# Neighbouring attentions of a four-layer transformer as one pipeline each, with a normalisation moved into its steps

**Profile.** The page is one execution under the profiler, slowest core; times in us unless marked ns, Lnnn a source line. Parts: engine busy times, 40 slices in busy tenths (PEclk is TensorE's granted clock), DMA queues, the critical chain, the costliest instruction groups (busy, mean ns, idle before and its releaser), DMA issues. The chain is left out here.

```text
span 5613.3 us, 286641 instructions
## 1 busy us (share of the span) xinstructions
PE 4269.2 (76%) x120935; PEld 3390.4 (60%) x120944; DVE 3162.7 (56%) x11206; ACT 1923.5 (34%) x5305; POOL 2217.1 (39%) x4133
## 2 busy tenths in 40 slices
PE   6989975254899877734799898618886988858987
PEld 5877753132566667722577786415555877747866
DVE  3545569532344577779554455573333656765556
ACT  3544421011343333323454453102223543325632
POOL 3434420176333466610233442007883436643310
PEclk9989987555899766666899999759997989979999
DMA  3000001333100111100000001203431000000001
GB/s 83 4 6 18 18 20 43 71 63 57 27 0 0 21 27 27 27 12 0 2 0 1 20 19 31 49 13 77 79 66 35 0 5 19 17 7 2 0 2 30
DMA packets 379914, 139.90 MB, mean 25 GB/s; under 512 B 216118, under 2 KB 372870, under 8 KB 379430
## 3 DMA queue, kind: packets, MB, share of 16 engines
q1 hardware_dynamic: 344822, 107.59, 8.2%
q0 software_dynamic: 34816, 28.34, 3.6%
HBM read 91.45 MB, written 43.85 MB: 24 GB/s over the span
## 5 line engine op out<-in xcount | busy, mean ns | idle before, releaser
L855 DVE TENSOR_REDUCE rowmax<-ps 128x16 f32<-128x1024 f32 x512 | 627.1, 1225 | 795.1 <-PE ps L541 795.1
L559 PE MATMUL ps<-qT,kblock 32*64 32x64 f32 x36864 | 982.0, 235 | 34.1 <-issue 27.8
L559 PEld LDWEIGHTS ps<-qT,kblock 32*64 32x64 f32 x36864 | 812.6, 140 | 82.2 <-issue 33.7
L423 POOL TENSOR_TENSOR vareps<-meanvar,eps 128x1 f32<-128x1 f32 x576 | 109.6, 190 | 1824.7 <-DVE negmean L834 1824.7
L541 PE MATMUL ps<-kblock,qT 32*64 32x128 f32 x16384 | 824.7, 304 | 7.4 <-issue 6.7
L583 PE MATMUL ps<-v,probT 64*64 64x64 f32 x36864 | 800.4, 234 | 11.0 <-ACT probT L759 4.4
L583 PEld LDWEIGHTS ps<-v,probT 64*64 64x64 f32 x36864 | 717.0, 147 | 111.6 <-issue 107.5
L759 ACT ACTIVATE probT<-ps 128x1024 f32<-128x1024 f32 x512 | 524.5, 1024 | 735.7 <-PE ps L570 735.0
L460 POOL TENSOR_TENSOR kblock<-kT,key_scale 128x512 f32<-128x512 f32 x576 | 603.2, 1047 | 86.0 <-ACT kT L739 60.3
L541 PEld LDWEIGHTS ps<-kblock,qT 32*64 32x64 f32 x16384 | 498.0, 142 | 145.0 <-issue 116.7
L642 PE MATMUL ps<-consts,xn 128*128 128x128 f32 x576 | 193.4, 336 | 373.2 <-ACT xn L744 158.5
(11 more groups left out here) (324 smaller groups left out, 9224.2 us busy)
## 6 DMA issues: line engine op xcount, KB each, us to landing
ctxT<-in_ctxT SPq DMA_DIRECT2D x256, 64.0 KB, 1.8
held<-in_g_w SPq DMA_DIRECT2D x16, 836.0 KB
ctxT<-in_ctxT SPq DMA_DIRECT2D x256, 32.0 KB, 1.8
table<-prob SPq DMA_DIRECT2D x32, 256.0 KB, 2.4
x_dram<-x_res SPq DMA_DIRECT2D x32, 256.0 KB, 2.3
x_res<-x_dram SPq DMA_DIRECT2D x16, 512.0 KB, 7.3
x_res<-in_x SPq DMA_DIRECT2D x8, 512.0 KB, 7.2
x_res<-in_e_w SPq DMA_DIRECT2D x64, 64.0 KB, 1.8
```

The source lines that it names most:

```text
L559: mm = nc.tensor.matmul(out, k.kblock[rows, buf, h, S * b:S * b + S], k.qT[rows, buf, S * b:S * b + S], start=not softmax or (first and h ...
L855: nc.vector.tensor_reduce(spread, heads, AX.X, ALU.max).then_inc(k.max_raw, 1)
```

**Starting point.**

| what | before |
|---|---|
| median of three runs | 5614.79 us |
| profiled execution, own time | 5615.16 us |
| its span | 5613.3 us |
| PE busy | 4269.2 us (76%) |
| DVE busy | 3162.7 us (56%) |
| GpSimd (POOL) busy | 2217.1 us (39%) |
| ScalarE (ACT) busy | 1923.5 us (34%) |
| mean granted TensorE clock | 0.847 |

**Computes.**

```python
x = x + _L0_attn_ref(_layernorm(x), ...)
x = x + _L0_xattn_ref(_layernorm(x), ctx_1024, ...)
x = x + _L0_ffn_ref(_layernorm(x), ...)
x = x + _L1_attn_ref(_layernorm(x), ...)
x = x + _L1_xattn_ref(ctx_1024, _layernorm(x), ...)
x = x + _L1_ffn_ref(_layernorm(x), ...)
x = x + _L2_attn_ref(_layernorm(x), ...)
x = x + _L2_xattn_ref(_layernorm(x), ctx_1024, ...)
x = x + _L2_ffn_ref(_layernorm(x), ...)
x = x + _L3_attn_ref(_layernorm(x), ...)
x = x + _L3_xattn_ref(_layernorm(x), ctx_1024, ctx_1024, mask, ...)
x = x + _L3_ffn_ref(_layernorm(x), ...)
# an attention, as in _L1_xattn_ref
q, k, v = decoded @ Wq.T + bq, encoded @ Wk.T + bk, encoded @ Wv.T + bv   # 16 heads of 8
qk = einsum('bhqd,bhkd->bhqk', q, k); qk = where(isnan(qk), -inf, qk)
attn = softmax(qk); attn = where(isnan(attn), 0, attn); v = where(isnan(v), 0, v)
z = einsum('bhqk,bhkd->bhqd', attn, v).reshape(B, Sq, D)                  # heads not moved back
return layer_norm(z + decoded) * gamma + beta
# _L3_xattn_ref has no softmax: mix of where(mask, -inf, score), then layer_norm(residual + o)
# _L3_ffn_ref normalises its input once more, attends, and ends with a mixture of 8 experts
```

**Change tried.** Four chains replace nine separate attentions. In a chain, tile number `it` runs over 128 tiles (192 in the last chain), and each part of a step looks up which attention its tile belongs to; so at a border the last tiles of one attention and the first of the next are in the same steps, and each attention keeps semaphores of its own. Only between chains are semaphores cleared and engines joined. `prenorm_pass` is gone: in the chain the normalisation for L3_ffn's tile is done two steps ahead (statistics) and one step ahead (the product) of the step that starts it, with the power on GpSimd. In L1_xattn the guard is done one step later than before, ahead of the row maximum in DVE's order; the mix, the store and load of z and the closing norm are one step later too, and its depth is 12.

```diff
+CHAINS = [["L0_attn", "L0_xattn"], ["L1_attn", "L1_xattn"], ["L2_attn", "L2_xattn"], ["L3_attn", "L3_xattn", "L3_ffn"]]
...
+PRENORM = 2
 
 
 def depth_of(name):
 
-    return {"L1_xattn": 11, "L3_xattn": 10}.get(name, 8)
+    return {"L1_xattn": 12, "L3_xattn": 10}.get(name, 8)
+
+
+def mix_back(name):
+
+    return 6 if name == "L1_xattn" else 5
 
 
 def post_back(name):
 
-    return {"L1_xattn": 8, "L3_xattn": 7}[name]
+    return {"L1_xattn": 9, "L3_xattn": 7}[name]
 
 
...
+class Part:
+
+
+    def __init__(self, name, did, tile):
+        self.name, self.did, self.tile = name, did, tile
+        self.a = ATTENTIONS.index(name)
+        self.softmax = name != "L3_xattn"
+        self.projects = name != "L1_xattn"
+        self.cross = name in CROSS
+        self.added = name in MASK_ROWS or name == "L1_attn"
+
+    def columns(self):
+
+        return bass.ds(self.tile * P, P)
+
+
+class Chain:
+
+
+    def __init__(self, names):
+        self.names, self.steady, self.total = names, None, TILES * len(names)
+
+    def semaphores(self, k, new):
+
+        self.yv_psum, self.front_psum = new("yv_psum"), new("front_psum")
+        self.did = [{signal: new(f"{signal}_{name}") for signal in signals(name)} for name in self.names]
+
+    def stage(self, it, back):
+
+        if self.steady is not None:
+            return self.steady
+        return (it - back) // TILES if 0 <= it - back < self.total else None
+
+    def part(self, it, back):
+
+        s = self.stage(it, back)
+        return None if s is None else Part(self.names[s], self.did[s], it - back - TILES * s)
+
+    def name(self, it, back):
+
+        if self.steady is not None:
+            return self.names[self.steady]
+        return self.names[max(0, min(len(self.names) - 1, (it - back) // TILES))]
+
+    def mixing(self, it):
+
+        for back in (5, 6):
+            part = self.part(it, back)
+            if part is not None and mix_back(part.name) == back:
+                return part, back
+        return None, None
+
+    def normed(self, it, later):
+
+        for name in POST_NORM:
+            back = post_back(name) + later
+            part = self.part(it, back)
+            if part is not None and part.name == name:
+                return part, back
+        return None, None
+
+    def prenormed(self, it, back):
+
+        part = self.part(it, back)
+        return part if part is not None and part.name == "L3_ffn" else None
+
+    def fronts(self, it):
+
+        if self.steady is not None:
+            return it
+        return min(self.total + (1 if self.names[-1] == "L3_xattn" else 3), it)
+
+    def run(self, eng, step, depth=None):
+
+        at = 0
+        for s, name in enumerate(self.names):
+            lead = depth or max(depth_of(n) for n in self.names[max(0, s - 1):s + 1])
+            first = -(-(TILES * s + lead) // NB)
+            ahead = PRENORM if "L3_ffn" in self.names[s:s + 2] else 0
+            last = (TILES * (s + 1) - ahead) // NB
+            for it in range(at, NB * first):
+                step(it, it % NB)
+            self.steady = s
+            with eng.Fori(first, last) as group:
+                for u in range(NB):
+                    step(NB * group + u, u)
+            self.steady = None
+            at = NB * last
+        for it in range(at, self.total + (depth or depth_of(self.names[-1])) - 1):
+            step(it, it % NB)
+
+
+def after(eng, c, signal, it, back, each=1):
+
+    if c.steady is None and it < back:
+        return
+    s = c.steady if c.steady is not None else min(len(c.names) - 1, (it - back) // TILES)
+    if signal in c.did[s]:
+        count = it - back - TILES * s + 1
+        eng.wait_ge(c.did[s][signal], each * (count if c.steady is not None else min(TILES, count)))
+
...
+        early = c.prenormed(it, -PRENORM)
+        if early is not None:
+            buf = (par + PRENORM) % NB
+            after(pool, c, "pre_mv_done", it, -PRENORM)
+            nc.gpsimd.tensor_tensor(k.pre[:, buf, 2:3], k.pre[:, buf, 1:2], k.eps[:, 0:1],
+                                    ALU.add).then_inc(early.did["pre_var_done"], 1)
+            after(pool, c, "pre_var_done", it, -PRENORM)
+            nc.gpsimd.tensor_tensor(k.pre[:, buf, 3:4], k.pre[:, buf, 2:3], k.half_power[:, 0:1],
+                                    ALU.pow).then_inc(early.did["pre_rstd_done"], 1)
...
+        if mixes is not None:
+            after(pe, c, "exp_done", it, mb)
+            after(pe, c, "v_done", it, mb)
+            if not mixes.projects or not mixes.softmax:
+                after(pe, c, "on_done", it, mb + 1)
...
+        early = c.prenormed(it, 1 - PRENORM)
+        if early is not None:
+            buf = (par + PRENORM - 1) % NB
+            after(dve, c, "pre_rstd_done", it, 1 - PRENORM)
+            nc.vector.tensor_scalar(k.held[:, early.columns()], k.x[:, early.columns()], k.pre[:, buf, 0:1],
+                                    k.pre[:, buf, 3:4], ALU.subtract, ALU.mult).then_inc(early.did["pre_held"], 1)
...
+        early = c.prenormed(it, -PRENORM)
+        if early is not None:
+            buf = (par + PRENORM) % NB
+            after(dve, c, "pre_held", it, 0)
+            nc.vector.bn_stats(k.pre_stats[:, buf, :], k.x[:, early.columns()]).then_inc(early.did["pre_mv_part"], 1)
+            after(dve, c, "pre_mv_part", it, -PRENORM)
+            nc.vector.memset(k.pause[:, 2:3], 0.0)
+            nc.vector.bn_aggr(k.pre[:, buf, 0:2], k.pre_stats[:, buf, :]).then_inc(early.did["pre_mv_done"], 1)
+        if start is not None:
+            if c.steady is None and early is None:
+                after(dve, c, "pre_held", it, 0)
+            after(dve, c, "nmr_done", it, 3)
+            if early is not None:
+                nc.vector.memset(k.pause[:, 3:4], 0.0)
+            nc.vector.bn_stats(k.stats[:, par, :],
+                               stream_of(k, start.name)[:, start.columns()]).then_inc(start.did["mv_part"], 1)
...
+        if guard is not None:
+            after(dve, c, "guard_done", it, 5)
+            nc.vector.tensor_scalar(k.probT[:, b5, :], k.probT[:, b5, :], 0.0, None,
+                                    ALU.max).then_inc(guard.did["exp_done"], 1)
+        mixes, mb = c.mixing(it)
+        if mixes is not None and mixes.softmax:
             inv = k.rowinv[:, :].rearrange("p (u h e) -> p u h e", u=2, e=1)
...
-        if name == "L1_xattn" and active(it, 4, ends):
-            dve.wait_ge(k.guard_done, upto(it, 4, ends))
-            nc.vector.tensor_scalar(k.probT[:, b4, :], k.probT[:, b4, :], 0.0, None, ALU.max).then_inc(k.exp_done, 1)
-    tile_pipeline(dve, step, depth_of(name), unroll=NB)
...
-            if stage == "L3_ffn":
-                prenorm_pass(k, m)
...
-            if stage in ATTENTIONS:
-                with phase(k, attention_semaphores), nc.Block() as block:
+            for names in CHAINS:
+                if stage != names[0]:
+                    continue
+                c = Chain(names)
+                with phase(k, c.semaphores), nc.Block() as block:
                     @block.sync
...
```

More of the change, by code:

```diff
@@ new lines, with signals @@
+CHAINS = [["L0_attn", "L0_xattn"], ["L1_attn", "L1_xattn"], ["L2_attn", "L2_xattn"], ["L3_attn", "L3_xattn", "L3_ffn"]]
+def signals(name):
+    names = ["mv_part", "mean_done", "mv_done", "var_done", "rstd_done", "nmr_done", "xn_done", "kT_done", "xT_done",
+             "kblock_done", "first_rows", "s2_psum", "exp_done", "v_done", "o_psum", "on_done"]
+    if name in CROSS:
+        names += ["ctx_loaded", "loads_passed"]
+    if name != "L1_xattn":
+        names += ["oT_done", "y_read"]
+    if name != "L3_xattn":
+        names += ["low_rows", "s1_psum", "mT_done", "max_raw", "max_rest", "max_done", "inv_done"]
+    if name in OUT_BIAS or name in POST_NORM:
+        names += ["bias_done"]
+    if name in POST_NORM:
+        names += ["held_done", "post_mv_part", "post_mean_done", "post_mv_done", "post_var_done", "post_rstd_done",
+                  "post_nmr_done", "post_scaled", "post_gained", "post_done"]
+    if name == "L1_xattn":
+        names += ["v_raw", "v_high_done", "v_low_done", "guard_done", "max_guarded", "sum_done", "z_stored", "z_loaded",
+                  "post_sum"]
+    if name == "L3_xattn":
+        names += ["mask_done"]
+    if name == "L3_ffn":
+        names += ["pre_mv_part", "pre_mv_done", "pre_var_done", "pre_rstd_done", "pre_held"]
+    return names
@@ L374, in head_pos @@
 def head_pos(g, h):
     return (g % 2) * 512 + (g // 2) * GH * S + h * S
[L379 to L410, removed]
@@ L413, in attention_pool, with attention_loads, stage_loads, passed @@
-def attention_pool(k, pool, name):
-    nc = k.nc
[L416 to L422, removed]
+def attention_loads(k, sp, c):
+    def stage_loads(s, name):
+        did, first = c.did[s], TILES * s
+        def passed(sem, value):
+            if positive(value):
+                sp.wait_ge(sem, value)
+                sp.sem_inc(did["loads_passed"], 1)
```

(201 more changed lines are left out.)

504 lines of the change are left out of this document (174 added, 330 removed).

**Estimate beforehand.** The prediction took drain, barrier and fill at five borders, and a ring of PE and DVE in L1_xattn, to set the time. 161 + 50 - 3 = 208 us gained gave 5407 us; it predicted 5405, range 5340 to 5470.

**Effect.** Run time went down by 2.7%.

The changed kernel takes 5459.96 us (median of four runs, 5454.95 to 5463.29) against 5609.99 us for the kernel before in the same four rounds. The ratio is 0.973, with a 95% interval of 0.9709 to 0.9751: 150 us less, where 208 to 210 were forecast. 5460 lies within the stated range of 5340 to 5470, near its upper end.

What follows compares the result with a forecast made beforehand.

Steps and rivals of the forecast that it cites:

- The borders: Five borders between attentions: merging drain and fill, with the normalisation pass before L3_ffn gone, gains 161 us.
- The count of score matmuls: Matmuls missing from windows around the five borders, priced as time: 37, 12, 32, 26 and 79 us, together 186.
- The kept-back term: At the five borders, 25 us of the 186 stay lost in border steps.
- The reason given for the remainder: Border steps carry both attentions' kinds of work, for which 25 us were allowed.
- L1_xattn: 50 us forecast: In L1_xattn, moving the guard ends PE's wait for it; steps go from 8.4 to 7.6 us, gaining 50 us.
- a floor: In L1_xattn, DVE's busy time of about 6.7 us a step plus 0.3 of short waits then limits the step.
- 64 steps were counted: In L1_xattn, the saving of 0.8 us a step was multiplied by 64, giving 50 us.
- The added normalisation: Inside L3_ffn's steps, about 0.9 us of DVE and 0.75 us of GpSimd work added; loss 0 to 10 us, taken 3.
- The strongest way to the other side: DVE's order becomes the bound; 0.9 us in 256 steps loses 230 us against 186 gained, about 5660 us; slower: 0.03.

**Why the prediction was right in direction and range, and 55 us too low in the time.**

**What made the kernel faster.** Three things, in the order of their size, together the 155.0 us between the two profiled spans. Merging the drain and fill of neighbours at five borders: about 82 us (66 at the first four, by the traces of before and after with the L1 border taken as the 15.0 us that parting it again cost; 16.5 at the last, by the kernel in which only that border was parted). The normalisation pass of its own, gone: 41.7 us. The guard's new place in L1_xattn: the remaining 31 us by the traces, and, when it alone was put back, 33.7 us on the chip and 41.5 us in the three stretches around L1_xattn. All three were named ahead with their signs, and their sum was sized too high. With four borders parted again the whole kernel took 47.5 us more than a kernel with all of them merged on the same chip, some 18 us less than the traces' 66: stretches that the edit does not touch scatter by some microseconds from build to build.

**The borders: 161 us forecast, about 124 measured.** The count of score matmuls that were missing in the windows around the borders gave 186 us, from which 25 us were kept back for border steps. The kept-back term is the one that missed. Take the time from four tiles ahead of a border to 24 behind it, less the steady pace on either side (5.11 us a step in L0_attn and 5.54 in L0_xattn, for example). By this measure the kernel before loses 30.4 us at L0, 31.3 at L2, 24.3 from L3_attn to L3_xattn and 76.4 from L3_xattn to L3_ffn, 162 us where the count had 174; the changed kernel still loses 13.0, 16.1, 5.4 and 17.4 us, 52 us where 25 were kept back for all five. At L1, where the steps of the two attentions differ most, parting the border cost 15.0 us; the count had 12.

The reason given for the remainder, two kinds of work in one step, is not what costs. With nine more steps written out in PE's program at each border, and no other work, 14.9, 16.1, 2.6 and 13.9 us were added at those four borders: 1.5 to 1.8 us a step at the three where PE sets the pace. The changed kernel's own border steps, nine written out at L0 and L2 and twelve at the last border, lose 1.4 to 1.8 us each, so that they belong to two attentions adds nothing that shows. With the same nine steps written out for the three other engines the four borders took 0.4 to 2.1 us more. PE stops for its own code. Two rows of the changed kernel's timeline, inside a block of scores (start, duration, engine, line, then the idle time before it):

```profile
401.90 0.38 PE L653 MATMUL ps<-qT,kblock 32*64 32x64 f32 x9
...
403.28 0.28 PE L653 MATMUL ps<-qT,kblock 32*64 32x64 f32 x3 [1.00 <-issue]
```

Between 375 and 450 us there are eight such stops of 0.97 to 1.53 us from one matmul's start to the next one's, 9.5 us in all, and between 500 and 575 us, in the loop, none over 0.8. Counting the instructions recorded for PE, weight loads included, from stop to stop gives 512, 768, 512, 512, 257, 511 and 513: whole multiples of 256 within one, whatever the code does there; these are 14 blocks of 256 for seven stops, so PE stood still at about every second crossing. The instruction queue moved 16 packets of 16,384 bytes in that stretch and none between 500 and 575 us.

By the Trainium skill, in "Runtime: NRT & Kernel Launch", section "Instruction fetch mechanics", instruction memory is refilled in 16 KiB blocks of 256 instructions, and crossing a block is "mostly hidden". The block and its size agree with this trace; at these eight crossings it is not hidden in PE's program: PE stands still for about 1 us at each.

**L1_xattn: 50 us forecast, 31 to 41 measured.** The guard, DVE's lower bound on the exponentials, was to move to the next step, so that PE no longer waits for it, and the step was to go from 8.4 to 7.6 us. It went from 8.42 to 7.82. What held: the guard was PE's wait. With it put back alone PE waited 53.2 us for it in 300 us and the step was 8.52 us. What was sized too high is how much of that wait would go. In the changed kernel PE's idle time stays at 1.75 us a step (1.77 before), because two other operations became the last ones. PE's waits from 1934 to 2290 us of the changed kernel:

```profile
PE ps L738 <- POOL kblock L553: 58.7, 23, 4.2
PE ps L738 <- DVE rowmax L984: 20.5, 18, 1.8
```

What got shorter in this kernel is PE's busy time: 263.81 us for 40 steps before, 6.60 a step, and 274.06 for 46 after, 5.96. The mean granted clock in these stretches went from 0.64 to 0.73, between its two levels of 1.2 and 2.4 GHz (0.5 and 1.0 in the profile), and with the guard put back it was 0.60. The windows of before and after (PE, PEld, DVE, ACT, POOL busy, clock, DMA share, GB/s):

```profile
1960.00:2296.00 336.00, 263.81 (x8114) 235.94 (x8109) 250.96 (x801) 114.33 (x280) 214.67 (x482) 0.64 0.19 27
```

```profile
1934.00:2290.00 356.00, 274.06 (x9253) 243.88 (x9256) 266.76 (x915) 127.98 (x321) 245.68 (x545) 0.73 0.20 29
```

The higher clock is not what shortened most of the step, though. In the kernel whose three other engines had nine more steps written out, with the guard at its new place, the clock here stayed at 0.65. Its windows view and PE's waits from 2000 to 2300 us:

```profile
2000.00:2300.00 300.00, 243.75 (x7573) 217.89 (x7567) 229.97 (x758) 106.43 (x264) 204.89 (x453) 0.65 0.20 29
```

```profile
PE ps L739 <- POOL kblock L554: 33.0, 13, 2.9
PE ps L739 <- DVE rowmax L985: 21.1, 25, 1.4
```

Over the same 48 middle tiles of L1_xattn in each trace:

| kernel | step, us | PE busy | PE idle | clock |
|---|---|---|---|---|
| before | 8.42 | 6.66 | 1.77 | 0.63 |
| guard put back | 8.52 | 6.87 | 1.65 | 0.60 |
| others' steps written out, guard moved | 7.91 | 6.46 | 1.44 | 0.65 |
| changed | 7.82 | 6.02 | 1.79 | 0.72 |

So with the clock hardly changed (0.63 or 0.60 to 0.65) the new place of the guard goes with a step that is 0.5 to 0.6 us shorter, 0.2 to 0.3 of it PE's wait. In the changed kernel, at 0.72, PE's work is another 0.4 us shorter, but its waits are longer by nearly as much, and the step is only 0.1 us shorter. Why the clock came out at 0.65 in one build and at 0.72 to 0.74 in the four others with the moved guard was not tried.

The steps are now uneven, from 5.8 to 10.0 us (6.9 to 9.1 before). DVE's 7.0 us, 6.7 busy and 0.3 of short waits, was not a floor, since eight of the 48 middle steps took 5.8 us. The 6.7 added up records that overlap: by the windows view DVE was busy 250.96 us for 40 steps before, 6.27 a step, and 266.76 for 46 after, 5.80. It had held stretched operations: the first split of the maximum took 472 ns a time before and 335 after, where the same operation takes 175 in L3_ffn. And 64 steps were counted, of which the first ones had been shorter already before.

**The added normalisation: 3 us forecast, about nothing measured.** The middle of L3_ffn takes 92.0 us for 18 tiles against 91.9, and PE's wait for the maximum is 10.2 us in 42 steps against 10.4 in 43. DVE did the extra work in time in which it had waited for scores and mixed sums: its idle time ahead of the reciprocal fell from 37.0 us in 43 steps to 11.7. This row of after has what is left of it:

```profile
L966 DVE RECIPROCAL rowinv<-ps 128x16 f32<-128x16 f32 x43 | 11.1, 257 | 11.7 <-PE ps L677 11.7
```

The strongest way to the other side was that DVE's order becomes the bound and 0.9 us more land in every step of four attentions. It did not come, for this reason, and its price of 230 us was too high from the start: the added operations stand in the steps of L3_ffn alone. The middles of L3_attn and L3_xattn took 92.0 and 102.2 us against 91.9 and 102.0.

**What to carry to other kernels.**

Before pricing the removal of a pipeline's drain and fill, look at how the same steps run when they are written out: compare the pace of the written-out steps with the loop's, and keep the difference in the forecast, since merging removes the barrier but not the written-out code. For an engine with hundreds of instructions a step, hold the loops as long as they can be. When the last wait of a ring is taken away, ask which operation comes next to last; here 1.3 us a step of waiting for one operation went, and the step became 0.6 us shorter.

**What the runs showed of the hardware that was not expected.**

- PE's written-out code cost about 1 us at about every second crossing of 256 instructions, and 1.5 to 1.8 us a step here where PE sets the pace (9 more steps, 13.9 to 16.1 us), with about 415 recorded matmuls and weight loads a step. Written out for DVE, ScalarE and GpSimd, with about 5 to 11 recorded operations a step, the same nine steps cost 0.4 to 2.1 us a border, no more than the scatter.
- An operation of one element a partition on GpSimd tripled in time by what DVE does beside it. The sum of variance and eps in L1_xattn, before and after, 1960 to 2296 and 1934 to 2290 us:

```profile
L423 POOL TENSOR_TENSOR vareps<-meanvar,eps 128x1 f32<-128x1 f32 x40 | 7.6, 190 | 101.1 <-DVE negmean L834 101.1
```

```profile
L516 POOL TENSOR_TENSOR vareps<-meanvar,eps 128x1 f32<-128x1 f32 x46 | 27.6, 600 | 87.7 <-DVE negmean L949 87.7
```

The guard now runs right behind the operation that releases this sum, and the two end together. The timeline of after, first DVE, then GpSimd:

```profile
2060.85 0.68 DVE L953 TENSOR_SCALAR probT<-probT 128x1024 f32<-128x1024 f32 x1
```

```profile
2061.02 0.57 POOL L516 TENSOR_TENSOR vareps<-meanvar,eps 128x1 f32<-128x1 f32 x1 [2.67 <-DVE negmean L949]
2061.66 0.55 POOL L519 TENSOR_TENSOR rstd<-vareps,half_power 128x1 f32<-128x1 f32 x1
```

With the guard put back the sum took 191 ns again. These 0.41 us stand at the head of GpSimd's ten operations that end in kblock, PE's new last wait; what they alone cost the step was not tried. The Trainium skill, "GPSIMD Engine Reference", section "Specifications", lists the SBUF interfaces of GpSimd as shared with VectorE, with contention from DVE instructions in a two-port mode or with two SBUF inputs; that the guard runs in such a mode no run here shows, the stretched sum agrees.
- The guard itself took 877 ns in the mean in its old place and 696 in the new one. The median hardly differs (680 and 693 ns): at the old place some took up to 1548 ns, at the new one none over 756. With the guard put back its median was 680 ns and its longest 1542. What stretches it was not tried.
